# Routing of tokens run as events of the first attention's pipeline

**Trace summary.** The page is one execution under the profiler, slowest core; times in us unless marked ns, Lnnn a source line. Parts: engine busy times, 40 slices in busy tenths (PEclk is TensorE's granted clock), DMA queues, the critical chain, the costliest instruction groups (busy, mean ns, idle before and its releaser), DMA issues. The chain is left out here.

```text
span 3466.5 us, 45901 instructions
## 1 busy us (share of the span) xinstructions
PE 2674.2 (77%) x14144; PEld 1619.2 (47%) x14144; DVE 1899.9 (55%) x3349; ACT 946.5 (27%) x1915; POOL 928.9 (27%) x1408
## 2 busy tenths in 40 slices
PE   4666699999999800005998968999998597999998
PEld 3555455555555400003444434555554496666443
DVE  4444666666666468984787854444443385332222
ACT  2332255554555400001111102433333111222000
POOL 1110133222222234433454521221222002221232
PEclk8887699999999955557999986999999778999998
DMA  3233222222222121111333336554452523443343
GB/s 111 106 122 131 44 49 72 69 66 71 69 54 60 43 91 48 48 44 80 112 143 109 133 145 159 130 129 113 114 154 69 216 106 125 129 129 117 97 146 109
DMA packets 147805, 352.32 MB, mean 102 GB/s; under 512 B 22649, under 2 KB 35001, under 8 KB 135234
## 3 DMA queue, kind: packets, MB, share of 16 engines
q1 hardware_dynamic: 126530, 266.57, 25.4%
q0 software_dynamic: 11904, 37.76, 3.8%
q10 hardware_dynamic: 9216, 46.14, 3.7%
HBM read 204.11 MB, written 144.70 MB: 101 GB/s over the span
## 5 line engine op out<-in xcount | busy, mean ns | idle before, releaser
L301 DVE TENSOR_REDUCE c_at_mx<-c_ps 128x1 f32<-128x512 f32 (+3 forms) x704 | 438.1, 641 | 300.4 <-PE c_ps L225 292.6
L356 ACT ACTIVATE c_at_pt<-c_ps 128x512 f32<-128x512 f32 (+1 forms) x704 | 389.0, 560 | 390.8 <-PE c_ps L244 383.8
L345 POOL TENSOR_SCALAR_AFFINE_SELECT c_at_pt<-c_at_pt 128x128 f32<-128x128 f32 (+2 forms) x704 | 240.7, 346 | 646.2 <-ACT c_at_pt L356 644.9
L301 DVE TENSOR_REDUCE b_at_mx<-b_ps 128x1 f32<-128x512 f32 (+3 forms) x352 | 219.6, 640 | 310.6 <-PE b_ps L225 309.9
L225 PE MATMUL c_ps<-c_at_k,c_at_q 96*128 96x512 f32 (+3 forms) x1024 | 358.9, 404 | 0.0
L1557 PE MATMUL l_ps<-l_wqkv,l_xt 128*128 128x512 f32 x768 | 352.8, 612 | 5.4 <-ACT l_xt L1389 5.4
L244 PE MATMUL c_ps<-c_at_q,c_at_k 98*128 98x512 f32 (+1 forms) x704 | 305.8, 435 | 33.9 <-DMA c_at_q<-c_at_mxl 29.3
L356 ACT ACTIVATE b_at_pt<-b_ps 128x512 f32<-128x512 f32 (+1 forms) x352 | 195.3, 560 | 367.7 <-PE b_ps L248 358.2
L345 POOL TENSOR_SCALAR_AFFINE_SELECT b_at_pt<-b_at_pt 128x128 f32<-128x128 f32 (+2 forms) x352 | 126.1, 360 | 512.4 <-ACT b_at_pt L356 512.1
L1523 PE MATMUL l_ps<-keep_square,keep_best 128*64 128x128 f32 x2 | 0.6, 406 | 332.3 <-PEq L1095 332.3
L1557 PEld LDWEIGHTS l_ps<-l_wqkv,l_xt 128*128 128x128 f32 x768 | 146.3, 196 | 178.3 <-issue 164.5
(11 more groups left out here) (304 smaller groups left out, 5023.7 us busy)
## 6 DMA issues: line engine op xcount, KB each, us to landing
c_at_q<-q SPq DMA_DIRECT2D x192, 128.0 KB, 3.1
b_at_q<-q SPq DMA_DIRECT2D x96, 256.0 KB, 5.1
b_at_k<-k SPq DMA_DIRECT2D x96, 256.0 KB, 5.6
ye<-m_ye SPq DMA_DIRECT2D x72, 256.0 KB, 2.0
m_h<-h SPq DMA_DIRECT2D x16, 1024.0 KB, 7.3
h<-a_built SPq DMA_DIRECT2D x8, 1024.0 KB, 3.9
q<-a_qh SPq DMA_DIRECT2D x32, 256.0 KB, 2.0
q<-a_ql SPq DMA_DIRECT2D x32, 256.0 KB, 2.3
```

What stands on the lines that cost most here:

```text
L301: dve.tensor_reduce(to, of, AX.X, ALU.max, negate=True).then_inc(at.max, 1)
L345: pool.affine_select(diagonal, diagonal, [[0, len(heads)], [1, P]], ALU.is_ge, 0.0, base=0, channel_multiplier=-1).then_inc(at.kept, 1)
L356: act.activation(at.pt[:, x % RING, 0:w], ps[at.t_banks[x % len(at.t_banks)]][:, 0:w], ACT.Exp).then_inc(at.probs, 1)
```

**Starting point.**

- time, median of 3 runs: 3469.33 us (3465.89 to 3470.7)
- profiled execution's own time: 3468.25 us
- its span in the trace: 3466.5 us
- TensorE busy: 2674.2 us (77%)
- VectorE busy: 1899.9 us (55%)
- ScalarE busy: 946.5 us (27%)
- GpSimd busy: 928.9 us (27%)

**Reference program.**

```python
h = h + attention(layernorm(h))              # 32 heads of 16, 8 kv heads, causal
# spline layer, on layernorm(h), with the residual on h
hn = layernorm(h)
y  = hn + spline(hn)
# inside spline(x):
xf = (x - mean(x)) * rsqrt(var(x) + 1e-5) * gamma + beta
tile_sigs    = slope signs, 64 tiles, each on its own 8 features
cluster_sigs = sign(mean of 8 tiles' signs)  # 8 clusters
best_cluster = argmax(sign(xf) @ cluster_sigs.T)
tile_idx     = argmax(sign(xf) @ tile_sigs.T  within best_cluster)
x_slice      = the 8 features of xf that belong to tile_idx
tile_min, tile_max = min and max of x_slice over all tokens of a tile
```

**Change tried.** The routing stage is gone. Each of its steps is now an event of the first attention's pipeline, at the end of a sequence, spread over the steps of the next one; the loop over sequences is written out. Signs are turned by TensorE and multiplied with weighted tile and cluster signs there, in place of the sums on VectorE. The first norm's scaling is one operation per tile on VectorE, and only the residual add is on GpSimd; gamma and beta stay on GpSimd, tile by tile. The rest of the chain is on VectorE as before, in pieces. `h` stays on the chip between the two and is stored once.

```diff
+        PRODUCT, PRODUCT_TAKEN = [LAG + 12 + 4 * t for t in range(NT)], [LAG + 15 + 4 * t for t in range(NT)]
+        STATS, AGGR = [n + 2 for n in PRODUCT_TAKEN], PRODUCT_TAKEN[-1] + 4
+        CENTRE = AGGR + 4
+        AGAIN, AGAIN_AGGR = [CENTRE + 4 + 2 * t for t in range(NT)], CENTRE + 13
+        SCALED = [AGAIN_AGGR + 4 + t for t in range(NT)]
+        AFFINE = [n + 2 for n in SCALED]
+        SIGN = [AFFINE[0] + 4 + 2 * t for t in range(NT)]
+        H_STORE, H_LOAD = AGAIN_AGGR, SCALED[-1] + 6
+        SIGN_TURN, SIGN_TAKEN = [SIGN[-1] + 4 + 3 * t for t in range(NT)], [SIGN[-1] + 6 + 3 * t for t in range(NT)]
+        KEY = SIGN_TAKEN[-1] + 2
+        KEYED, KEY_MAX, CHOSEN = KEY + 2, KEY + 4, KEY + 6
+        PICK, PICKED = [KEY + 8 + t for t in range(NT)], [KEY + 13 + t for t in range(NT)]
+        ENDS, SPREAD_ENDS, FOLD, BEST = KEY + 18, KEY + 20, KEY + 23, KEY + 25
...
 GpSimd
-                each_sequence(pool, lambda seq: attend_pool(pool, at, seq))
+                def inverse(i):
+                    def root(q):
+                        pool.wait_ge(var_ready, q * 2 + i + 1)
+                        pool.tensor_tensor(r[i][:], ve[i][:], power[:], ALU.pow).then_inc(rstd_ready, 1)
+                    return root
+                def add_centred(q, t):
+                    pool.wait_ge(centred_ready, q * NT + t + 1)
+                    pool.tensor_tensor(h[:, t], h[:, t], centred[:, t], ALU.add).then_inc(hn_ready, 1)
+                def affine(q, t):
+                    pool.wait_ge(xf_ready, q * NT + t + 1)
+                    pool.tensor_tensor(xf[:, t], xf[:, t], gamma[:], ALU.mult).then_inc(gamma_done, 1)
+                    pool.wait_ge(gamma_done, q * NT + t + 1)
+                    pool.tensor_tensor(xf[:, t], xf[:, t], beta[:], ALU.add).then_inc(affine_done, 1)
+                attend_pool(pool, at, whole,
+                            [(AGGR + 1, at_last(inverse(0)))] + [(CENTRE + 1 + 2 * t, at_tile(add_centred, t)) for t in range(NT)]
+                            + [(AGAIN_AGGR + 1, at_last(inverse(1)))] + [(AFFINE[t], at_tile(affine, t)) for t in range(NT)])
...
 ScalarE
+                def take_sign(q, t):
+                    act.wait_ge(affine_done, q * NT + t + 1)
+                    act.activation(sign[:, t], xf[:, t], ACT.Sign).then_inc(sign_ready, 1)
+                def take_turned(q, c):
+                    act.wait_ge(sign_psum, q * NT + c + 1)
+                    if c == 0 and q > 0:
+                        act.wait_ge(key_psum, q)
+                    act.copy(sign_t[:, c], ps[PRODUCT_BANK][:]).then_inc(sign_taken, 1)
...
 VectorE
+                def centre(q, t):
+                    if t == 0:
+                        dve.wait_ge(rstd_ready, q * 2 + 1)
+                    dve.tensor_scalar(centred[:, t], h[:, t], mv[0][:, t, 0:1], r[0][:, t:t + 1], ALU.subtract, ALU.mult).then_inc(centred_ready, 1)
+                def pick(q, t):
+                    dve.wait_ge(chosen, q + 1)
+                    dve.wait_ge(affine_done, q * NT + t + 1)
+                    dve.tensor_tensor(picked[:, t].rearrange("p (n s) -> p n s", s=SLICE), xf[:, t].rearrange("p (n s) -> p n s", s=SLICE),
+                                      keep["onehot"][:, q * NT + t].unsqueeze(2).to_broadcast([P, NTILE, SLICE]), ALU.mult).then_inc(pick_ready, 1)
...
+                attend_dve(dve, at, ps, whole, out, out_free,
+                           [(CHUNK_LO, lower)] + [(PRODUCT_TAKEN[t], at_tile(take_product, t)) for t in range(NT)]
+                           + [(STATS[t], at_tile(first_stats, t)) for t in range(NT)]
+                           + [(AGGR, at_last(aggregate(0))), (AGGR + 1, at_last(variance(0)))]
+                           + [(CENTRE + t, at_tile(centre, t)) for t in range(NT)]
+                           + [(AGAIN[t], at_tile(second_stats, t)) for t in range(NT)]
+                           + [(AGAIN_AGGR, at_last(aggregate(1))), (AGAIN_AGGR + 1, at_last(variance(1)))]
+                           + [(SCALED[t], at_tile(scale, t)) for t in range(NT)]
+                           + [(KEYED, at_last(take_key)), (KEY_MAX, at_last(greatest)), (CHOSEN, at_last(choose))]
+                           + [(PICK[t], at_tile(pick, t)) for t in range(NT)]
+                           + [(PICKED[t], at_tile(gather, t)) for t in range(NT)]
+                           + [(ENDS, at_last(find_ends)), (SPREAD_ENDS, at_last(spread_ends)), (FOLD, at_last(fold)), (BEST, at_last(best))])
...
 TensorE
+                def turn_sign(q, c):
+                    n = q * NT + c
+                    if c == 0:
+                        pe.wait_ge(h_done, n + NT)
+                        pe.wait_ge(sign_ready, n + NT)
+                    else:
+                        pe.wait_ge(sign_taken, n)
+                    for t in range(NT):
+                        last = pe.transpose(ps[PRODUCT_BANK][:, t * P:(t + 1) * P], sign[:, t, c * P:(c + 1) * P], ident)
+                    last.then_inc(sign_psum, 1)
+                def keys(q):
+                    pe.wait_ge(sign_taken, q * NT + NT)
+                    for t in range(NT):
+                        for c in range(NT):
+                            last = pe.matmul(ps[PRODUCT_BANK][:, t * NTILE:(t + 1) * NTILE], sign_t[:, c, t * P:(t + 1) * P], weigh[:, c],
+                                             start=(c == 0), stop=(c == NT - 1))
+                    last.then_inc(key_psum, 1)
...
-def phase_route(nc, carried, keep, a, scratch):
...
-        phase_route(nc, carried, keep, a, scratch)
```

More of the change, by code:

```diff
@@ L62, in host_constants @@
         "c_pe": pe,
+        "c_weigh": weigh,
         "c_small": small,
@@ L346, in attend_pool @@
                                channel_multiplier=-1).then_inc(at.kept, 1)
+        for late, do in events:
+            g = group_done(at, seq, s, late)
+            if g is not None:
+                do(g)
 def attend_act(act, at, ps, seq, events):
@@ L464, in phase_project @@
         nm.buffers(sb, "ln")
-        square, wo, wscale, slope_sign = (keep[n] for n in ("square", "wo", "wscale", "slope_sign"))
+        square, wo, wscale, ssign = (keep[n] for n in ("square", "wo", "wscale", "ssign"))
         ident, ones = square[:, 0], square[:, 2]
@@ L848, in _ @@
                         selection(s + 1, 1)
[L849 to L852, removed]
         keep["ended"].append(signals)
@@ L885, in phase_attend @@
         h = sb("h", [P, NT, D])
+        small = sb("small", [P, NTILE + 2 * GRID])
+        gamma = sb("gamma", [P, D])
+        beta = sb("beta", [P, D])
+        power = sb("power", [P, NT])
+        weigh = sb("weigh", [P, NT, NTILE])
+        stats, mv, ve, r = ([sb(f"{n}{i}", [P, NT, *w]) for i in range(2)] for n, w in (("stats", (6,)), ("mv", (2,)), ("ve", ()), ("r", ())))
+        centred = sb("centred", [P, NT, D])
+        xf = sb("xf", [P, NT, D])
+        sign = sb("sign", [P, NT, D])
+        sign_t = sb("sign_t", [P, NT, T])
+        key = sb("key", [P, NT, NTILE])
+        kmax = sb("kmax", [P, NT])
+        pen = sb("pen", [P, NT, NTILE])
+        picked = sb("picked", [P, NT, D])
+        ends = sb("ends", [P, 2, NT])
+        cand = sb("cand", [P, 2, NT, NTILE])
+        cmax = sb("cmax", [P, 2, NTILE])
+        consts = sem("consts")
+        pool_set = carried["set"]
         ready = sem("ready")
@@ L895, in phase_attend, with at_last, event, at_tile @@
         h_out = sem("h_out")
+        stats_ready = sem("stats_ready")
+        mv_ready = sem("mv_ready")
+        var_ready = sem("var_ready")
+        rstd_ready = sem("rstd_ready")
+        centred_ready = sem("centred_ready")
+        hn_ready = sem("hn_ready")
+        xf_ready = sem("xf_ready")
+        gamma_done = sem("gamma_done")
+        affine_done = sem("affine_done")
+        sign_ready = sem("sign_ready")
+        sign_psum = sem("sign_psum")
+        sign_taken = sem("sign_taken")
+        key_psum = sem("key_psum")
+        key_ready = sem("key_ready")
+        kmax_ready = sem("kmax_ready")
+        chosen = sem("chosen")
+        pick_ready = sem("pick_ready")
+        picked_ready = sem("picked_ready")
+        ends_ready = sem("ends_ready")
+        cand_ready = sem("cand_ready")
+        fold_ready = sem("fold_ready")
+        whole = Sequence(0, 0, first=True, last=True)
+        def at_last(do):
+            def event(g):
+                if g % at.per_seq == at.per_seq - 1:
+                    do(g // at.per_seq)
+            return event
+        def at_tile(do, t):
+            return at_last(lambda q: do(q, t))
+        def tiles(q):
+            return slice(q * NT, (q + 1) * NT)
         with nc.Block() as block:
@@ L904, in _ @@
                     load_heads(sp, at, 0, g)
-                each_sequence(sp, lambda seq: attend_sp(sp, at, seq))
+                loads = [(small, a["c_small"].partition_broadcast(P)), (gamma, a["gamma"].partition_broadcast(P)),
```

(124 more changed lines are left out.)

228 lines of the change are left out of this document (55 added, 173 removed).

**Effect.** Run time went down by 3.1%.

The changed kernel takes 3361.98 us (median of 4 runs, 3360.42 to 3365.23) against 3468.75 us for the kernel before: a ratio of 0.9694, interval 0.9677 to 0.9711, so 107 us or 3.1% faster. The profiled execution took 3362.48 us, its span is 3360.7 us.

What follows compares the result with a forecast made beforehand. The prediction took TensorE to bound the attention stage, with routing then running alone on the path. From 3469 us it took off 281 us and added back 107 us: 3295 us, range 3230 to 3350 us.

Steps and rivals of the forecast that it cites:

- What comes off: Routing behind the last residual write: 331 us with TensorE idle go, about 50 us stay for the last sequence, 281 us off.
- The amounts of added work: Attention of the other seven sequences: per sequence about 5.5 us more on TensorE and 22 us more on VectorE.
- I put 7 us on it, and 3 us on GpSimd steps: Attention, per sequence: 7 us for norm or pick steps delaying the next scores, 3 us for GpSimd delaying VectorE or masking.
- the slower case: Attention: inserted steps stall TensorE fully and its clock falls with idle time; 300 us and more back, about 3500 us; chance 0.03.
- VectorE at 62 going to 80%: Attention stage: VectorE's busy share was to rise from 62% to some 80% with the added work.
- The 84 to 88 us per sequence in that sum: Attention: the time a sequence was taken to need, about 84 to 88 us, used for VectorE's expected load.
- a compare of 4.16 us beside long GpSimd operations: Old routing stage: a 256-element compare on VectorE, cited as partly waiting, so only 22 of some 37 us were counted.
- The way to a slower kernel that was named: Attention: every inserted step stalls TensorE by its whole length: 22 us VectorE, 15 us GpSimd, 6 us its own per sequence.
- 107 were put: Attention: the total coming back, seven sequences at 15 or 16 us each, about 107 us.

**Why the prediction was right in direction and wrong in size.**

It forecast 3295 us (3230 to 3350), 174 us faster; 107 us were measured. The main cause of the outcome: 282 us of routing with TensorE idle left the path, and 160 us came back in the attention stage that took the work in, where VectorE's and GpSimd's added pieces hold up TensorE and its clock falls behind these waits. Shown by span: routing behind the last residual write went from 331.0 to 48.9 us, attention from 847.2 to 1006.9 us.

- What comes off was right: 281 us were forecast, 282 measured, with 48.9 us left behind the last residual write for the 50 that were estimated.
- The amounts of added work were right too. For TensorE about 5.5 us per sequence were forecast; with three quarters of this work left out the attention stage was 31 us shorter, which makes an estimated 6 us per sequence for all of it. For VectorE 22 us per sequence were counted, and it was busy for 21 us more in each.
- The step that failed is the term "I put 7 us on it, and 3 us on GpSimd steps": 10 us per sequence for the time that the pieces on VectorE and GpSimd hold TensorE up. The right thing to hold it against is the kernel before with its residual load moved out of the way (attention stage 799.7 us). Against it the added work costs 207 us, 30 per sequence; less TensorE's own 6 that is some 24 us, not 10. Up to 10 us of the 207 may belong to the written-out loop, which alone made the stage of the kernel before 10 us longer; this was not tried apart. Three things were missing in the term.
- First, the clock. A wait was priced at its length. But TensorE at 2.4 GHz falls to 1.2 GHz behind waits of 0.3 to 1.9 us each, mostly a few in a row, and stays there for 3 to 10 us. Between first and last scores it ran for 223 us at 1.2 GHz, against 45 us in the kernel before with its load moved: 178 us more, worth up to 89 us of work by estimate, beside 73 us more of idle time. With TensorE's own 41 us these two make up to 203 of the 207. In the prediction a falling clock stood only in the slower case, as a result of idle time by the whole length of every step. With the picks and gathers (VectorE's two operations that take a token's 8 features out of 512) cut to an eighth, waits for row maxima fell by 15 us, and the attention stage by 41. The Trainium skill, "TensorE: Matmul & The Clock Gate", section "A second HAM failure mode: psum-queue depth-cycling", says that a TensorE which idles for short moments between groups of matmuls can swing between the two rates; the trace agrees, with 7 us at 1.2 GHz behind waits of 0.98, 0.60 and 0.81 us.
- Second, density. VectorE at 62 going to 80% was taken as the measure; it reached only 64 to 69%, as a sequence took 126 us. (The 84 to 88 us per sequence in that sum fit the first one alone; in the kernel before the later ones took some 103.) What counted was where the pieces lie: four gathers of 1.1 us in four steps running, with two score banks between VectorE and TensorE. With the same gathers three steps apart and 55 to 64 steps later the kernel took 3331.2 us, 31 less.
- Third, the overlap with GpSimd. The prediction had seen it (a compare of 4.16 us beside long GpSimd operations), took it as a reason to count less work for VectorE, and put 3 us per sequence on all of GpSimd's pieces. A centring (VectorE's first-norm scaling of one tile) of 0.54 us took up to 1.49 beside a residual add of 1.27 us. With the adds begun three steps later, and the second norm's statistics two, the kernel took 3325.7 us, 36 less, of which 34 in the attention stage: 5 us per sequence at this one place. The Trainium skill, "SBUF — State Buffer", section "Who interferes with whom", calls the port pair that the two engines share an exclusive lock; the trace agrees: two centrings ended 0.29 and 0.28 us behind the adds that had begun before them.
- Two terms of opposite sign were not in the sum. The stage starts 10.5 us later, as VectorE waits for a constant of the routing ahead of its first row maximum. And the change, in setting new steps for the residual's store and load, mostly took away a collision that the kernel before paid for: moving its load by four steps alone made the kernel before 51 us faster (3419.5 us, ratio 0.9845), and its attention stage 47.5 us shorter. Without this gain, which has nothing to do with routing, the change would have brought about 60 us, by estimate. The collision is not gone altogether: the changed kernel issues the load 1.3 us ahead of the transfer of the row maxima, and TensorE waits 11.9 us in all for that transfer, where it waited 29.3 before and 5.6 with the load moved.
- The way to a slower kernel that was named, every piece stalling TensorE by its whole length, did not come about: 43 us per sequence were named, 30 measured. Its other half, the falling clock, did.

The total was off by 67 us, less than that one term, and this is luck: the added work cost 207 us where 107 were put, and a gain of 47.5 us that had not been looked for cancelled part of it. From the kernel before to the changed one the parts are, by span, -282 for the routing, +10.5 for the start, +207 for the added work, -47.5 for the collision and +6 for the later stages, which were not followed up: -106 us.

Still open: of the 207 us, 41 are TensorE's own work by estimate, and picks and gathers account for 41 and the placing of the adds for 34 in the stage, each taken away alone. The rest is some 90 us. By the waits and the places where the clock falls it lies at the products, which wait for the residual write (21.5 us), at the transposes of the signs, which wait for ScalarE (14.5 us), at the second norm's scaling, and at the residual's load, behind which the row maxima come late; none of these was tried in the changed kernel.

**What to carry to other kernels.**

When work is moved into a pipeline that is bound by TensorE, price each event by what it does to the step it lies in, and count the low clock behind it, not the average load of its engine: the same gathers cost 31 us more or less by their place. Look at GpSimd operations that run beside VectorE operations in such a stretch: a centring beside a residual add took up to 1.49 us instead of 0.54. Look also where large transfers are issued beside small ones that TensorE is about to need. Before a gain is credited to a change, move each new issue step by itself in the old kernel: here one number was worth 51 us.

**What was not expected of the hardware.**

Waits of at most 1.9 us each brought TensorE from 2.4 to 1.2 GHz for 3 to 10 us, at the same steps of nearly every sequence. One transfer of 1 MB on one queue, issued 0.15 us ahead of a small one on another, made TensorE wait 3.2 us; issued four steps later, it cost 51 us less. A loop over six sequences costs nothing that shows: written out, the kernel took 13 us more.
